# Mamba and attention on one core: GpSimd adds scan products in pairs, and dense layers are cut and woven by weight

## The chip, the cores and the metric

One of the eight cores of a Trainium2 chip runs the whole program. The metric is the device time of one launch in microseconds (us), the median over runs.

## The reference, cut to what matters

A batch of 16 elements, each with 1152 positions (1024 image patches embedded from 29 features, 128 text tokens) of width 128. Two Mamba layers come first, then an expert attention layer.

```python
# Mamba layer, for each element; d = 256 channels, n = 16 states
xs = silu(causal_conv4(xin) + cb)
dt, Bc, Cc = split(xs @ Wx)
delta = softplus(dt @ Wdt + bdt)
hs = exp(delta * A) * hs + (delta * xs)[..., None] * Bc      # along 1152 positions
y  = sum_n(hs * Cc) + xs * Dsk
h  = layernorm(h + (y * silu(z)) @ Wo) * g + b
# then: router, three attentions with 8 heads (temporal, spatial, cross), an MLP
att = softmax(q @ k.T);  o = att @ v
```

## The kernel before, in words

Everything lies transposed, with the 128 features on the partitions and the 1152 positions along the free dimension, in float32. A step list written in Python sets the order of the work, and each of the five engine blocks (SyncE, TensorE, ScalarE, VectorE, GpSimd) walks through the same list and takes its own part of each step. Engines are tied by semaphores alone, and each one's queue is in order, so the list's order is what an engine cannot overtake.

**The pipeline.** While attention runs for element b (steps "A"), the rest of Mamba runs for element b+1 ("R"), and the head of Mamba for element b+2 ("H"). `PROLOGUE` and `SECOND_HEAD` start this with Mamba alone, `BODY` is a hardware loop of 14 passes, `LAST_BODY` has no head, `EPILOGUE` has attention alone. `M_ORDER` (from `mamba_order`) is cut at `SPLIT` into head and rest.

**Stages of a pass.** `beside` writes them out: *first* (norms, router, projections), the first maxima (`t_tops`, alone), the first exponentials (`t_exps`), second maxima (`s_tops`), second exponentials (`s_exps`), *turn*, third maxima (`c_tops`), third exponentials (`c_exps`), *end* (MLP). `woven` merges the attention steps of a stage with a stretch of Mamba steps, in such a way that both lists are used up in the same proportion, by the weights that `weight` gives to each step. A maximum's unit is two TensorE matmuls of 512 columns (L754) into a ring of two pairs of PSUM banks, and one VectorE reduction (L1187); an exponential's unit is two score matmuls (L780), one ScalarE activation (L966), and half of the value matmuls (L798).

**The scan.** A layer has 48 steps: 16 states n times three thirds k of 384 positions, for both halves u of the channels. Step r: TensorE broadcasts B's row (L673, "pick"), VectorE multiplies it with delta*xs (step "drive", L1098), ScalarE makes two decays (L859), VectorE runs two `tensor_tensor_scan` (L1109), GpSimd copies the last column for the next third (L1250, in two thirds of the steps) and multiplies the state by C (L1255), and TensorE adds the product onto PSUM with an identity (`accumulate`, L597, two float32 matmuls for each step, two records each). Products live in a ring of 4 (`state`); TensorE comes `LAG` = 2 steps behind; SyncE loads C's rows (L502) three steps ahead. After 16 steps, "gate" (L1118) multiplies by silu(z).

**The dense layers.** "conv" (12 matmuls for each u), "dbc", "dt", "z", "cen" go through `dense` (L579), three chunks of 384 columns one behind the other, as one step with weight 1.9. "small" and "delta" (L1075 to L1088) are the pieces of softplus that VectorE does around ScalarE's logarithm. "load" brings tokens, text and positions into `xs`, and waits until `xs` is free: after "cen" of the second layer.

```python
        i = 0 if at[1] >= len(second) or (at[0] < len(first) and done[0] / total[0] <= done[1] / total[1]) else 1
    order = woven(first, rest[SPLIT:place("scan", 0, 40)]) + t_tops
    order += woven(s_tops, rest[place("sums", 0):second])
    order += woven(c_tops, rest[place("sums", 1):] + head[:ENTRY])
    order += woven(c_exps, head[ENTRY:place("scan", 0, 14)])
```

## Time and profile before

| | us |
|---|---|
| median of 3 runs | 16826.47 (16818.27 to 16828.23) |
| the profiled execution | 16810.22, its span 16808.4 |
| PE busy | 12885.5 (77%), mean granted clock 0.891 |
| DVE busy | 10709.9 (64%) |
| ACT busy | 7110.8 (42%) |
| POOL busy | 3090.7 (18%) |
| DMA queue of the kernel | 676.42 MB, 16.8% of 16 engines |

PE is TensorE's matmuls (PEld its weight loads), DVE VectorE, ACT ScalarE, POOL GpSimd, SP SyncE. Shares are of the whole span, over stages that have different limits. PEclk in the rows is the granted TensorE clock as a share of full speed. A row of a group gives busy us and mean ns of one instruction, then, behind the bar, the idle time of the engine just before them and what ended it. DVE's recorded time of an instruction includes any time for which it was held up after it had been issued.

### The profile page before, as it was taken

To read this page: it belongs to the slowest core of one execution; us is meant where nothing else is said; L and a number is where in the kernel's file an instruction comes from. 1 tells how busy PE (TensorE), PEld (TensorE's weight loads), DVE (VectorE), ACT (ScalarE), POOL (GpSimd) and SP (SyncE) were. 2 spreads that over 40 slices of the span, in tenths; PEclk is the share of its full clock that TensorE was granted. 3 is DMA by queue.
4 is the path that set the end of the run, shared out by engine and by line. 5 is a ranking of instruction groups with operands and counts; after the bars stand their busy time and mean duration, and the time that the engine had idled before them with its cause. 6 is when DMAs were issued, how large, how long until landed. Compare 5 with 4: busy or idle time off the path is not lost. (4 is left out here: it accounts for less than half of the span.)

```text
span 16808.4 us, 198320 instructions
## 1 busy us (share of the span) xinstructions
PE 12885.5 (77%) x62344; PEld 5574.0 (33%) x62344; DVE 10709.9 (64%) x12274; ACT 7110.8 (42%) x10099; POOL 3090.7 (18%) x2596
## 2 busy tenths in 40 slices
PE   5577777777778777787777877777777777877777
PEld 2233333333333333333333333333333333333232
DVE  6766575665756667666675656657666575666743
ACT  2234444344444434454345443444434444443434
POOL 2312221111211112111122211222111121111200
PEclk7788988989889898898889989899898888988989
DMA  1111211112111121111212111121111211112110
GB/s 39 48 39 39 58 36 39 39 34 56 39 47 33 31 54 39 47 38 30 49 39 56 39 35 40 39 58 36 41 39 32 55 39 47 34 33 51 38 39 16
DMA packets 378568, 690.30 MB, mean 41 GB/s; under 512 B 51888, under 2 KB 250544, under 8 KB 373760
## 3 DMA queue, kind: packets, MB, share of 16 engines
q1 hardware_dynamic: 377440, 676.42, 16.8%
q8 instruction: 566, 9.27, 0.2%
q14 instruction: 562, 4.60, 0.1%
HBM read 567.09 MB, written 106.46 MB: 40 GB/s over the span
## 5 line engine op out<-in xcount | busy, mean ns | idle before, releaser
L1187 DVE TENSOR_REDUCE max<-PS 128x2 f32<-128x768 f32 (+2 forms) x4608 | 3984.3, 919 | 1903.8 <-PE PS L754 1578.4
L754 PE MATMUL PS<-k_stack,big 128*128 128x512 bf16 x9216 | 3121.0, 439 | 1856.4 <-DVE max L1187 1491.6
L966 ACT ACTIVATE big<-PS 128x768 f32<-128x768 f32 (+2 forms) x4608 | 3396.9, 784 | 1522.9 <-PE PS L780 1174.1
L1255 POOL TENSOR_TENSOR ring<-ring 128x768 f32<-128x768 f32 x1536 | 2801.4, 1824 | 3240.3 <-DVE ring L1109 3076.9
L597 PE MATMUL PS<-ring,W 128*128 128x384 f32 x6144 | 2509.2, 532 | 53.3 <-POOL ring L1255 35.5
L1109 DVE TENSOR_TENSOR_SCAN ring<-ring,last 128x384 f32<-128x384 f32 x2048 | 2302.2, 1164 | 307.4 <-ACT ring L859 179.1
L780 PE MATMUL PS<-big,k_stack 128*128 128x384 bf16 (+2 forms) x9216 | 2139.4, 329 | 222.8 <-ACT big L966 108.5
L859 ACT ACTIVATE ring<-delta,a_neg 128x384 f32<-128x384 f32 x3072 | 1713.0, 608 | 1342.4 <-DVE ring L1109 1068.4
L1098 DVE TENSOR_TENSOR ring<-dx,PS 128x768 f32<-128x768 f32 x1536 | 1438.4, 936 | 1122.6 <-PE PS L673 1122.3
L754 PEld LDWEIGHTS PS<-k_stack,big 128*128 128x128 bf16 x9216 | 670.6, 102 | 4177.0 <-DVE max L1187 3427.2
L798 PE MATMUL PS<-big,v_aug 128*32 128x384 f32 (+2 forms) x18432 | 1931.4, 493 | 17.7 <-ACT big L966 17.7
L1250 POOL COPY last<-ring 128x2 f32<-128x2 f32 x1024 | 206.0, 201 | 8984.3 <-DVE ring L1109 8984.3
L597 PEld LDWEIGHTS PS<-ring,W 128*128 128x128 f32 x6144 | 1236.0, 208 | 630.0 <-issue 126.1
L780 PEld LDWEIGHTS PS<-big,k_stack 128*128 128x128 bf16 x9216 | 659.6, 98 | 2225.9 <-ACT big L966 1401.7
L673 PE MATMUL PS<-bc_parts,CB 96*128 96x384 bf16 x1504 | 529.1, 352 | 973.5 <-DVE ring L1098 915.5
L1109 DVE TENSOR_TENSOR_SCAN ring<-ring 128x384 f32<-128x384 f32 x1024 | 1136.9, 1151 | 188.4 <-ACT ring L859 161.7
L956 ACT ACTIVATE a_t<-PS 12x1024 bf16<-12x1024 f32 x192 | 121.7, 634 | 1815.8 <-PE PS L766 1815.3
L798 PEld LDWEIGHTS PS<-big,v_aug 128*32 128x32 f32 x18432 | 371.8, 109 | 786.0 <-issue 634.2
L1213 DVE TENSOR_TENSOR heads_o<-heads_o,PS 128x1024 f32<-128x1024 f32 x192 | 143.4, 748 | 738.0 <-PE PS L815 737.9
L673 PEld LDWEIGHTS PS<-bc_parts,CB 96*128 96x128 bf16 x1504 | 154.1, 102 | 1352.0 <-DVE ring L1098 1220.4
L579 PE MATMUL PS<-h_pad,conv_wi 128*128 128x384 f32 x1536 | 522.5, 497 | 9.8 <-ACT xs L882 3.9
L869 ACT ACTIVATE ring<-PS 128x1152 f32<-128x1152 f32 x48 | 54.2, 1130 | 1122.2 <-PE PS L579 1122.2
(174 smaller groups left out, 10353.5 us busy)
## 6 DMA issues: line engine op xcount, KB each, us to landing
ring<-c_dram SPq DMA_DIRECT2D x1536, 192.0 KB, 3.0
parts_dram<-parts SPq DMA_DIRECT2D x288, 288.0 KB, 2.8
k_stack<-parts_dram SPq DMA_DIRECT2D x576, 144.0 KB, 5.1
big<-parts_dram SPq DMA_DIRECT2D x576, 144.0 KB
big<-params SPq DMA_DIRECT2D x16, 3084.0 KB, 11.0
h_dram<-ring SPq DMA_DIRECT2D x16, 576.0 KB, 2.8
hA<-h_dram SPq DMA_DIRECT2D x16, 576.0 KB, 3.8
big<-zero_dram SPq DMA_DIRECT2D x32, 288.0 KB
```

Of the source, the lines that this page charges most:

```text
L579: x = mm(PS[0:rows, c, 0:C3], lhsT, rhs[:, c * C3:(c + 1) * C3], start=(i == 0), stop=(i == len(pairs) - 1))
L597: x = mm(PS[:, u, 0:C3], identf, state[:, r % RING, u, :], start=(n == 0), stop=(n == NS - 1))
L673: mm(PS[:, 2, 0:C3], pick[:, n, :], bc_parts[0:96, k * C3:(k + 1) * C3], start=True, stop=True).then_inc(S["b_bcast"], 1)
L754: x = mm(dst, q_stack[:, r, 2 * p + j, qb * P:(qb + 1) * P], k_stack[:, r, 2 * p + j, k0:k0 + WIDE], start=True, stop=not diag)
L780: x = mm(PS[:, base + j, s:C3], k_stack[:, r, h, kb * P:(kb + 1) * P], q_stack[:, r, h, qc * C3 + s:(qc + 1) * C3], start=True, stop=not diag)
L798: x = mm(PS[32 * h:32 * h + 32, VALUE, s:C3], v_aug[:, kb, 4 * (q % 2) + h, :], wts[:, (n + h // 2) % 4, h % 2, s:C3], start=(kb == 0), st ...
L859: x = A(decay[:, r % 2, u, :], delta[:, u, k * C3:(k + 1) * C3], ACT.Exp, scale=a_neg[:, col:col + 1])
L966: A(wts[:, n % 4, :, s:C3], PS[:, bank(step):bank(step) + 2, s:C3], ACT.Exp, scale=HD ** -0.5).then_inc(S[READ[step]], 1)
L1098: tt(state[:, r % RING, :, :], dx[:, :, k * C3:(k + 1) * C3], PS[:, 2, 0:C3].unsqueeze(1).broadcast_to([P, U, C3]), ALU.mult).then_inc(S[" ...
L1109: x = nc.vector.tensor_tensor_scan(state[:, r % RING, u, :], decay[:, r % 2, u, :], state[:, r % RING, u, :], 0.0 if k == 0 else last[:, u ...
L1187: reduce(max3[:, qb, 2 * p:2 * p + 2, c], PS[:, b0:b0 + 2, off:off + cols], AX.X, ALU.max).then_inc(S[READ[("max", q, i)]], 1)
L1255: add(state[:, r % RING, :, :], state[:, r % RING, :, :], c, ALU.mult).then_inc(S["out_ready"], 1)
```

## The change

1. **Pairs.** After the product of an odd step, GpSimd adds the product of the even step before it (a second `tensor_tensor` of 128x768, after a wait on its own product) and signals `pair_ready`. `accumulate` runs for pairs only: half as many identity matmuls. `drive` of an even step r now waits for the pair r-4, r-3 on GpSimd, of an odd step for TensorE's sum of that pair.
2. **Pieces.** cen, z, dbc and dt are three steps each in the list, conv six for each u (two taps of a third); `SPACE` gives Mamba steps weights of their own.
3. **Where stretches lie.** `SPLIT` goes from scan 24 to scan 18. In the loop: *first* has scans 18 to 33 beside it and 34 to 38 behind it; the first exponentials have scans 39 to 47 and the first layer's sums, gate and norm; the second maxima start with the affine step of layer 1; *turn* has scans 27 to 43 beside it and 44 to 47 behind it; the third maxima have the second layer's end and the head up to "bc_parts"; dt, abs, log, small, z, delta ("half of the first" layer) and scans 0 to 5 lie beside the third exponentials, scans 6 to 17 beside *end*.
4. **small.** VectorE keeps the comparison, ScalarE makes three passes of 1152 columns for each u, GpSimd the multiplication and the subtraction.
5. **load** goes into `m_t1` and `bc_rest` instead of `xs`, directly behind "sums" of the second layer, and waits for `y_sum` alone.

```diff
+PIECES = dict(cen=CH, conv=2 * CH, z=CH, dbc=CH, dt=CH)
+SPACE = dict(cen=2.0, conv=1.3, z=0.65, dbc=1.3, dt=0.65, cen_copy=2.4, dev=0.6, silu_x=1.4, silu_z=1.4, dt_rows=2.5, bc_mid=1.4,
+             abs=3.5, log=2.5, affine=1.4, var=1.2, spread=1.2, emb=2.0, first=0.5, emb_add=0.6, rstd=0.8, norm=0.6,
+             bc_rest=0.6, bc_parts=0.6, small=1.0, delta=0.6, gate=0.6)
...
-    return order + [("affine", L), ("sum",)]
+    steps = []
+    for s in order + [("affine", L), ("sum",)]:
+        steps += [("chunk", s, c) for c in range(PIECES.get(s[0], 0))] or [s]
+    return steps
...
-ENTRY = place("scan", 0, 0)
-SPLIT = place("scan", 0, 24)
+HALF = place("chunk", ("dt", 0, 0), 0)
+SPLIT = place("scan", 0, 18)
...
-    order = woven(first, rest[SPLIT:place("scan", 0, 40)]) + t_tops
-    order += woven(t_exps, rest[place("scan", 0, 40):place("sums", 0)])
-    order += woven(s_tops, rest[place("sums", 0):second])
+    norm_done, second, tail = place("affine", 1), place("scan", 1, 0), place("sums", 1) + 1
+    order = woven(first, rest[SPLIT:place("scan", 0, 34)]) + rest[place("scan", 0, 34):place("scan", 0, 39)] + t_tops
+    order += woven(t_exps, rest[place("scan", 0, 39):norm_done])
+    order += woven(s_tops, rest[norm_done:second])
     order += woven(s_exps, rest[second:place("scan", 1, 27)])
-    order += woven(turn, rest[place("scan", 1, 27):place("sums", 1)])
-    order += woven(c_tops, rest[place("sums", 1):] + head[:ENTRY])
+    order += woven(turn, rest[place("scan", 1, 27):place("scan", 1, 44)]) + rest[place("scan", 1, 44):tail - 1]
+    order += woven(c_tops, rest[tail - 1:tail] + head[:1] + rest[tail:] + head[1:HALF])
...
-    order += woven(c_exps, head[ENTRY:place("scan", 0, 14)])
-    return order + woven(end, head[place("scan", 0, 14):SPLIT])
+    order += woven(c_exps, head[HALF:place("scan", 0, 6)])
+    return order + woven(end, head[place("scan", 0, 6):SPLIT])
...
-                        sp.wait_ge(S["m_full"], at(em, "m_full", SLOT[("cen", L)] + 1 - PER["m_full"]))
+                        sp.wait_ge(S["y_sum"], at(em, "y_sum", 0))
...
+                        taps = range(c % 2 * TAPS // 2, (c % 2 + 1) * TAPS // 2)
+                        x = dense([(conv_wi[:, l, j, u * P:(u + 1) * P], h_pad[:, j:j + T]) for j in range(TAPS)], c // 2, steps=taps)
...
-                        if r >= LAG:
-                            pe.wait_ge(S["out_ready"], at(em, "out_ready", r1 - LAG + 1))
+                        if r >= LAG and (r - LAG) % 2 == 1:
+                            pe.wait_ge(S["pair_ready"], at(em, "pair_ready", (r1 - LAG + 1) // 2))
...
+                        A(m_t1, dx[:, u, :], ACT.Identity, scale=-0.5, bias=1.0)
+                        A(m_t2, dx[:, u, :], ACT.Identity, bias=1.0).then_inc(S["one_plus"], 1)
+                        act.wait_ge(S["one_plus"], at(em, "one_plus", 2 * l + u + 1))
+                        A(m_t2, m_t2, ACT.Identity, bias=w("minus")).then_inc(S["small_in"], 1)
...
-                        if r >= RING:
-                            dve.wait_ge(S["y_sum"], at(em, "y_sum", r1 - RING + 1))
+                        if r >= RING and r % 2 == 0:
+                            dve.wait_ge(S["pair_ready"], at(em, "pair_ready", (r1 - RING) // 2 + 1))
+                        elif r >= RING:
+                            dve.wait_ge(S["y_sum"], at(em, "y_sum", (r1 - RING) // 2 + 1))
...
+                        if r % 2 == 1:
+                            pool.wait_ge(S["out_ready"], at(em, "out_ready", r1 + 1))
+                            add(state[:, r % RING, :, :], state[:, r % RING, :, :], state[:, (r - 1) % RING, :, :], ALU.add
+                                ).then_inc(S["pair_ready"], 1)
+                    elif what == "small":
+                        l, u = step[1:]
+                        pool.wait_ge(S["small_in"], at(em, "small_in", 2 * l + u + 1))
+                        add(m_t1, m_t1, dx[:, u, :], ALU.mult)
+                        add(m_t2, m_t2, dx[:, u, :], ALU.subtract).then_inc(S["small_ready"], 1)
```

## Rows read from the trace of the kernel before

**Rows 1.** The page's costliest groups: GpSimd's products, TensorE's sums of them.
```profile
L1255 POOL TENSOR_TENSOR ring<-ring 128x768 f32<-128x768 f32 x1536 | 2801.4, 1824 | 3240.3 <-DVE ring L1109 3076.9
L597 PE MATMUL PS<-ring,W 128*128 128x384 f32 x6144 | 2509.2, 532 | 53.3 <-POOL ring L1255 35.5
```

**Rows 2.** Windows by stage: us, busy PE PEld DVE ACT POOL, clock, DMA.
```profile
6980.60:7082.40 101.80, 56.65 (x210) 36.16 (x211) 71.29 (x87) 37.02 (x55) 31.47 (x24) 0.75 0.47 119
7082.40:7146.50 64.10, 47.56 (x227) 15.46 (x226) 56.79 (x80) 1.50 (x3) 0.00 (x0) 0.98 0.10 16
7146.50:7230.00 83.50, 76.17 (x582) 32.69 (x581) 30.80 (x39) 62.76 (x100) 14.52 (x8) 0.98 0.25 54
7230.00:7405.50 175.50, 131.29 (x462) 51.61 (x462) 127.95 (x149) 32.88 (x33) 0.00 (x0) 0.84 0.09 16
7405.50:7550.20 144.70, 136.47 (x826) 52.85 (x826) 91.51 (x95) 114.86 (x173) 55.09 (x54) 0.96 0.19 49
7550.20:7629.20 79.00, 54.57 (x203) 31.58 (x200) 74.55 (x73) 27.67 (x48) 37.25 (x25) 0.91 0.42 88
7629.20:7818.40 189.20, 130.60 (x418) 50.35 (x417) 126.33 (x149) 33.68 (x33) 4.41 (x2) 0.82 0.05 13
7818.40:7939.90 121.50, 112.62 (x745) 38.15 (x749) 43.24 (x52) 98.80 (x144) 28.08 (x28) 0.97 0.07 22
7939.90:8007.00 67.10, 52.04 (x235) 36.12 (x227) 39.69 (x48) 35.90 (x49) 22.55 (x21) 0.97 0.15 48
```

**Rows 3.** The tile hA: its loads, one for each element.
```profile
L510 SPq DMA_DIRECT2D hA<-h_dram x16: 320/337/432, 800.7 to 16086.2; - x16
```

**Rows 4.** Timeline of the prologue: start us, us, engine.
```profile
149.43 1.81 POOL L1255 TENSOR_TENSOR ring<-ring 128x768 f32<-128x768 f32 x1
...
149.87 3.02 DVE L1109 TENSOR_TENSOR_SCAN ring<-ring 128x384 f32<-128x384 f32 x2
...
152.82 0.92 DVE L1098 TENSOR_TENSOR ring<-dx,PS 128x768 f32<-128x768 f32 x1
...
153.40 1.81 POOL L1255 TENSOR_TENSOR ring<-ring 128x768 f32<-128x768 f32 x1
```

**Rows 5.** Sources L1109 and L1255: shortest, median, longest ns.
```profile
L1109 DVE TENSOR_TENSOR_SCAN ring<-ring,last x2048: 918/997/2201, 193.7 to 15820.8; 128x384 f32<-128x384 f32 x187
...
L1255 POOL TENSOR_TENSOR ring<-ring x1536: 1799/1814/2850, 133.5 to 15824.4; 128x768 f32<-128x768 f32 x192
```

**Rows 6.** Windows: second and third maxima of the last element, without Mamba.
```profile
16305.20:16416.30 111.10, 78.11 (x296) 22.46 (x293) 100.31 (x121) 2.62 (x5) 0.00 (x0) 0.97 0.11 15
16555.70:16654.10 98.40, 69.53 (x225) 12.96 (x223) 95.41 (x114) 1.46 (x3) 0.00 (x0) 0.94 0.04 6
```

**Rows 7.** Timeline of the third maxima: a convolution's block, the tokens.
```profile
7726.20 7.91 PE L579 MATMUL PS<-h_pad,conv_wi 128*128 128x384 f32 x24
...
7734.58 5.28 DVE L1187 TENSOR_REDUCE max<-PS 128x2 f32<-128x768 f32 x6 [7.15 <-PE PS L754]
...
7686.75 0.96 DVE L1187 TENSOR_REDUCE max<-PS 128x2 f32<-128x768 f32 x1 [11.81 <-PE PS L754]
```

**Rows 8.** Groups by line in the third maxima, and in the second (last row).
```profile
L1187 DVE TENSOR_REDUCE max<-PS 128x2 f32<-128x768 f32 x108 | 97.2, 952 | 61.8 <-PE PS L754 61.5
...
L1078 DVE TENSOR_TENSOR ring<-ring,dx 128x1152 f32<-128x1152 f32 x2 | 2.7, 1358 | 0.1
...
L1076 DVE TENSOR_SCALAR ring<-dx 128x1152 f32<-128x1152 f32 x2 | 1.5, 751 | 0.0
...
L903 ACT ACTIVATE dx<-ring 128x1152 f32<-128x1152 f32 x2 | 2.3, 1162 | 0.0
...
L1187 DVE TENSOR_REDUCE max<-PS 128x2 f32<-128x768 f32 x108 | 96.7, 952 | 42.2 <-PE PS L754 42.0
```

**Rows 9.** Timeline of VectorE: the first maxima's start.
```profile
7082.44 0.42 DVE L1187 TENSOR_REDUCE max<-PS 128x2 f32<-128x256 f32 x1 [15.12 <-PE PS L757]
```

**Rows 10.** Windows of line L597 alone in the second exponentials.
```profile
7405.50:7550.20 144.70, 36.95 (x100) 18.66 (x100) 0.96 0.19 49
```

More of the change, by code:

```diff
@@ L197 @@
 for _s in M_ORDER:
-    if _s[0] in SLOT_STEPS:
+    _s = _s[1] if _s[0] == "chunk" else _s
+    if _s[0] in SLOT_STEPS and _s not in SLOT:
         SLOT[_s] = len(SLOT)
@@ L207, in weight @@
     what = step[0]
+    if what == "chunk":
+        return SPACE[step[1][0]]
+    if what in SPACE:
+        return SPACE[what]
     if what == "scan":
@@ L267 @@
 EPILOGUE = of("A", A_ORDER)
-M_STEPS = dict(rstd=3, small=2, delta=3)
+M_STEPS = dict(rstd=3, small=1, delta=3)
 HEAD_M_STEPS = sum(M_STEPS.get(s[0], 0) for s in M_ORDER[:SPLIT])
@@ L575, in program, with dense @@
             def program(order, elements):
-                def dense(pairs, rows=P):
-                    for c in range(CH):
-                        for i, (lhsT, rhs) in enumerate(pairs):
-                            x = mm(PS[0:rows, c, 0:C3], lhsT, rhs[:, c * C3:(c + 1) * C3], start=(i == 0), stop=(i == len(pairs) - 1))
+                def dense(pairs, c, rows=P, steps=None):
+                    for i, (lhsT, rhs) in enumerate(pairs):
+                        if steps is not None and i not in steps:
+                            continue
+                        x = mm(PS[0:rows, c, 0:C3], lhsT, rhs[:, c * C3:(c + 1) * C3], start=(i == 0), stop=(i == len(pairs) - 1))
                     return x
@@ L602, in program @@
                 for who, step in order:
+                    c = None
+                    if step[0] == "chunk":
+                        step, c = step[1:]
                     what = step[0]
@@ L636, in program @@
                         l, u = step[1:]
-                        if u == 0:
-                            if l == 0:
+                        if c == 0:
+                            if u == 0 and l == 0:
                                 pe.wait_ge(S["m_read"], taken(em, ("spread", 0)))
-                            else:
+                            elif u == 0:
                                 pe.wait_ge(S["affined"], at(em, "affined", l))
-                        pe.wait_ge(S["m_read"], at(em, "m_read", SLOT[step]))
@@ L643, in program @@
-                        dense([(conv_wi[:, l, j, u * P:(u + 1) * P], h_pad[:, j:j + T]) for j in range(TAPS)]).then_inc(S["m_full"], 1)
+                            pe.wait_ge(S["m_read"], at(em, "m_read", SLOT[step]))
+                        taps = range(c % 2 * TAPS // 2, (c % 2 + 1) * TAPS // 2)
+                        x = dense([(conv_wi[:, l, j, u * P:(u + 1) * P], h_pad[:, j:j + T]) for j in range(TAPS)], c // 2, steps=taps)
+                        if c == 2 * CH - 1:
+                            x.then_inc(S["m_full"], 1)
@@ L648, in program @@
                     elif what == "dbc":
                         l = step[1]
-                        pe.wait_ge(S["m_read"], taken(em, ("conv", l, 1)))
-                        dense([(wx[:, l, u, :], xs[:, u, :]) for u in range(U)], SR).then_inc(S["m_full"], 1)
+                        if c == 0:
+                            pe.wait_ge(S["m_read"], taken(em, ("conv", l, 1)))
+                        x = dense([(wx[:, l, u, :], xs[:, u, :]) for u in range(U)], c, SR)
+                        if c == CH - 1:
+                            x.then_inc(S["m_full"], 1)
@@ L677, in program @@
                         l = step[1]
-                        for r in range(STEPS - LAG, STEPS):
-                            pe.wait_ge(S["out_ready"], at(em, "out_ready", STEPS * l + r + 1))
-                            accumulate(l, r)
+                        pe.wait_ge(S["pair_ready"], at(em, "pair_ready", STEPS * (l + 1) // 2))
+                        accumulate(l, STEPS - 1)
                     elif what == "lcen":
@@ L1113, in program @@
                         l, k = step[1:]
[L1114 removed]
+                        dve.wait_ge(S["y_sum"], at(em, "y_sum", (STEPS * l + NS * (k + 1)) // 2))
                         if k == 0:
@@ L1255, in program @@
                         add(state[:, r % RING, :, :], state[:, r % RING, :, :], c, ALU.mult).then_inc(S["out_ready"], 1)
+                        if r % 2 == 1:
+                            pool.wait_ge(S["out_ready"], at(em, "out_ready", r1 + 1))
+                            add(state[:, r % RING, :, :], state[:, r % RING, :, :], state[:, (r - 1) % RING, :, :], ALU.add
+                                ).then_inc(S["pair_ready"], 1)
+                    elif what == "small":
+                        l, u = step[1:]
+                        pool.wait_ge(S["small_in"], at(em, "small_in", 2 * l + u + 1))
+                        add(m_t1, m_t1, dx[:, u, :], ALU.mult)
+                        add(m_t2, m_t2, dx[:, u, :], ALU.subtract).then_inc(S["small_ready"], 1)
                     elif what == "sum":
@@ L1339, in pack @@
     parts["masks"] = masks
+    parts["minus"] = np.full((P, 1), -1.0, np.float32)
     parts["eps"] = np.full((P, 1), EPS, np.float32)
```

64 lines of the change are left out of this document (35 added, 29 removed).

## The prediction

> **What bounds the kernel now.** I read the page first. GpSimd multiplies 1536 products at 1.82 us, and TensorE spends 2509 us in 6144 records to add them up [rows 1]. The change gives GpSimd 768 more operations and takes half of TensorE's away, some 1255 us of its busy time. Whether that is time depends on the stage, so next come the windows of one pass of the loop [rows 2]; their edges are the first and last reduction or exponential of a stage. No share of the whole span helps: exponentials run with TensorE at 91 to 94% (76.17 of 83.5, 136.47 of 144.7, 112.62 of 121.5), *turn* with VectorE at 94% (74.55 of 79), and the second and third maxima, 175.5 and 189.2 us, with neither engine full (131 and 128, 131 and 126). The loads of hA give the period, (16086.2 - 800.7) / 15 = 1019 us for 14 loop passes and the last body, and 800.7 us of prologue [rows 3].
>
> **The step of the scan.** The prologue shows it with nothing beside it [rows 4]: GpSimd's product starts at 149.43, VectorE is given its two scans at 149.87, ends them 3.02 us later, drives the next step in 0.92, and the next product starts at 153.40: 3.97 us a step. By its source a scan takes 0.918 at the shortest and 2.201 at the longest, and GpSimd's product is 1.80 to 1.81 with one extreme at 2.85 [rows 5]. So the scan is held while GpSimd works: two scans at 1.0 after the product's end make up the 3.02, and the outlier of GpSimd is 1.81 + 1.0, the same thing the other way round. The two never overlap; a scan (1.0) starts some 0.2 us before the product's recorded end (149.43 + 1.81 = 151.24, against 152.89 - 1.95 = 150.94). The drive, with one operand in PSUM, is not held.
>
> That is the price of the change. An addition of the same size takes 1.8 as well, and from before to behind the scans between which it falls it holds VectorE 1.65 to 1.8 us for each two steps: 0.83 us a step, 3.97 becomes 4.8. From below the price is 0 (where TensorE is late anyway), from above 1.82 + a handoff of 0.4 (from 152.89 to 153.40) for each pair, 1.1 a step. I take 0.83, the nearest case of rows 4.
>
> The Trainium skill (SBUF — State Buffer, "SBUF: two separate sides") says that VectorE operations with two SBUF inputs and GpSimd share a pair of ports under an exclusive lock for a whole instruction. The trace agrees but for the last 0.2 us; by the rule as it stands the price would be 0.91 a step and the sum below some 90 us higher.
>
> **The maxima.** Without Mamba the second takes 111.1 and the third 98.4 us, VectorE-bound (100.31 and 95.41 busy) [rows 6]; Mamba adds 64 and 91. A block of 24 records of a convolution holds TensorE 7.91 us, and the reduction behind it waits 7.15; the one behind the tokens' load waits 11.81 [rows 7]. Over the stages reductions have 42.2 and 61.8 us of idle time before them [rows 8]. A chunk of two taps takes 7.91 / 6 = 1.32 us, of which the ring hides what it hid of the block, 0.76: 0.56 each, if enough maxima lie between two. Two blocks then cost 6.7 instead of 14.3, or 14.3 again where nothing is hidden; I take 9.
>
> Second maxima: -5.3 for conv; -8.4 for small, which has four VectorE operations fewer (2 x (2 x 0.75 + 2 x 1.36), [rows 8]); gate, norm, out-projection and their statistics go to the first exponentials, VectorE 3 and waits 11 by the same measure; dbc, dt and z in pieces -5. Together -33: 175.5 to 142.5. The bounds are -12 (only the VectorE work that leaves) and -54 (all 42.2 of idle as well).
>
> Third maxima: -3.8 for conv; -21 of VectorE for small and delta, which go to the third exponentials (per u three operations at 0.75, two and three at 1.36, a predicated copy at 1.4); their dt and z waits -10; the tokens' wait of 11.8 to 2, as the load now starts behind "sums", a whole norm before "emb"; cen and dbc in pieces -4. Together -48.5: 189.2 to 141. Bounds -31 (what leaves, with its waits) and -83 (21 and all 61.8 of idle). On SyncE the three loads now stand ahead of the store of h ("sum") and the store of C; both wait for work that ends later than the loads' issue, so nothing is late by it.
>
> **Where scans set the pace.** *first* [rows 2]: VectorE waits 15.1 us before the first maximum, for the stacks' DMAs [rows 9]; the part before is 86 us with 16 scans, 5.4 each, more than 4.8, but attention's own steps with two SBUF inputs are held too; I add 7 (bounds 0 and 16 x 0.83 = 13). Then five scans alone, 24 less 3 in which they overlap the weave, fill the 15 and go 6 beyond; their C loads queue on SyncE behind the stacks, worth 2. Together +15. The first maxima stay at 64.
>
> *turn*: 21 scans at 3.76 (79 / 21), in which VectorE's 6% idle hides nothing: 21 x 0.83 = +18 (bounds +8 and +24).
>
> Second exponentials: 27 scans need 27 x 4.8 = 130 us of the lock chain; TensorE's 136.5 lose half of L597, 36.95 / 2 [rows 10], and go to 118; ScalarE has 114.9. Chain at 130 with 5% of coupling: 136, -9 (bounds 126, which is TensorE at its 94%, and 146).
>
> First exponentials: nine scans for eight, -5.7 of TensorE for half of L597, + 11 for cen and its statistics, 82 at 91%: 91, +7.5.
>
> Third exponentials: scans 14 to 6, ScalarE 98.8 - 9 + 3 passes for each u of abs, relu and exp (7), log 2.3, small 3 x 2 x 1.16 = 7, silu 2.3, some five table loads at 1.28 [rows 2, 8]: 115, at 93% 124. +2.5, and up to +15: ScalarE waits here in small for GpSimd and VectorE, with exponentials queued behind it. *end*: 12 scans for 10, +2.
>
> **The sum.** One pass: +15 + 0 + 7.5 - 33 - 9 + 18 - 48.5 + 2.5 + 2 = -45.5; 14 passes -637. The last body has no head, so its third maxima gain 4 alone: +15 + 7.5 - 33 - 9 + 18 - 4 = -5.5. The prologue, nothing to cover it: 114 scans x 0.83 = +95, six scans fewer -24, small over ScalarE and GpSimd instead of VectorE some +4 in each of six places, +24 (bounds +10 and +40; 1152 columns on GpSimd are 1.81 x 1.5 = 2.7 us): +95. In all -548. From the profiled 16810 that is 16262; the median stands 16 above that run: 16280.
>
> **Rivals.** A difference under 0.2%, 34 us, can't be told from none.
>
> *TensorE is held for pairs* (ends slower). At every odd scan step TensorE waits for a pair, with scores and maxima queued behind. Where both scans slip in before the addition, the pair is up to 1.8 us late. Some 44 pairs of a pass lie beside work: all late by 1.8 is +79 a pass, 16280 + 15 x 79 = 17460. It decides from 0.8 us a pair (548 / (15 x 44)). For it: TensorE is the fullest engine in the exponentials. Against: TensorE is two steps behind, and a TensorE that is late itself finds the pair ready. 0.17.
>
> *Pieces hide nothing.* Each chunk holds the reductions as its share of the block did, and only work that leaves a stage counts: -12 and -31 instead of -33 and -48.5, +38.5 a pass for the two, 16280 + 14 x 38.5 + 21 = 16840, no difference or just slower. For it: a ring of two. Against: the 0.76 hidden behind every block. 0.15.
>
> *The lock is hidden.* Steps beside attention (5 to 8 us apart in *first* and the exponentials) have room: *first* +6, *turn* +8, second exponentials at 126: -29 a pass more, 16280 - 430 = 15850. For it: VectorE is at 63% (91.51 of 144.7) in the second exponentials. Against: the chain of 130 is latency, not share. 0.15.
>
> **How the numbers follow.** The forecast 0.50, its own range 16000 to 16600 (the maxima's bounds, 15 us a pass either way, and 0.1 us a step); 0.03 is left for the rest. The range for all: 15850 to 16950. Faster by over 34 us: 0.50 + 0.15 + 0.07 of the second rival + 0.02, with a little of the first, 0.76; slower 0.14 of the first, 0.06 of the second, 0.20; same 0.04.
>
> **What would show it.** Right: in the prologue 9.6 us for two steps and scans of up to 2 us in both; *turn* near 97; reductions idle for some 25 and 30 us instead of 42 and 62; no 11.8 wait at the tokens; L597 with half its records. Wrong: additions recorded over 2.8 us everywhere, or TensorE idle before L597 by hundreds of us, released by GpSimd; exponentials longer than before with TensorE under 80%; or maxima stages still over 165 us.

## The result, and the profile after

The changed kernel takes 16760.42 us (median of 5 runs, 16730.15 to 16766.47) against 16826.47 us of the kernel before beside it: a ratio of 0.9964, with a 95% interval of 0.9953 to 0.9975. It is faster by 0.4%, small but clear of the noise, where 3.2% were forecast; 16760 lies inside the stated range of 15850 to 16950, far from its centre. The profiled execution has a span of 16728.3 us, 80 less than before.

The windows of one pass, by the same edges as [rows 2] (stretch, us, busy us of PE, PEld, DVE, ACT and POOL with their counts, granted clock, DMA share, GB/s):

```profile
6979.90:7093.30 113.40, 64.65 (x202) 40.33 (x202) 96.76 (x103) 42.65 (x65) 56.05 (x41) 0.67 0.46 110
7093.30:7156.50 63.20, 45.78 (x223) 14.83 (x224) 56.72 (x81) 1.51 (x3) 7.12 (x4) 1.00 0.10 26
7156.50:7255.30 98.80, 85.78 (x634) 40.90 (x636) 38.77 (x48) 68.55 (x107) 26.97 (x14) 0.97 0.23 48
7255.30:7401.10 145.80, 111.23 (x398) 42.38 (x390) 119.10 (x136) 35.86 (x34) 10.88 (x4) 0.87 0.11 19
7401.10:7538.50 137.40, 120.17 (x775) 42.55 (x774) 116.43 (x96) 113.71 (x173) 84.16 (x67) 0.98 0.21 54
7538.50:7635.20 96.70, 55.31 (x156) 31.73 (x156) 85.04 (x73) 27.51 (x47) 61.73 (x37) 0.67 0.34 72
7635.20:7768.80 133.60, 106.85 (x389) 43.02 (x389) 104.61 (x129) 15.88 (x16) 5.07 (x3) 0.91 0.03 11
7768.80:7922.80 154.00, 125.99 (x724) 37.65 (x728) 34.56 (x39) 119.32 (x153) 27.87 (x19) 0.84 0.04 13
7922.80:7997.00 74.20, 54.19 (x213) 37.85 (x205) 56.59 (x54) 40.84 (x54) 39.62 (x31) 0.80 0.17 49
```

The loads of hA give the period, as in [rows 3]: (16008.5 - 905.9) / 15 = 1006.8 us instead of 1019.0, and a prologue of 905.9 instead of 800.7.

```profile
L522 SPq DMA_DIRECT2D hA<-h_dram x16: 319/337/431, 905.9 to 16008.5; - x16
```

The second and third maxima, which [rows 2] had at 175.5 and 189.2 us, are at 145.8 and 133.6. The third exponentials went from 121.5 to 154.0, the first from 83.5 to 98.8. The table holds means over passes 2 to 14 of each profiled execution, worked out from the first and last reduction or exponential of each stage, since the passes of one kernel differ in a stage by up to 6 us (the third exponentials of the changed kernel take 148.9 to 154.0). By that scatter, differences between two means of under some 1.5 us say little (an estimate).

| stage, us | before | forecast | after |
|---|---|---|---|
| first | 102.6 | +15 | 113.6 |
| first maxima | 64.2 | 0 | 63.4 |
| first exponentials | 83.9 | +7.5 | 100.8 |
| second maxima | 174.5 | -33 | 143.2 |
| second exponentials | 143.0 | -9 | 136.8 |
| turn | 79.8 | +18 | 96.6 |
| third maxima | 189.2 | -48.5 | 133.7 |
| third exponentials | 121.5 | +2.5 | 152.0 |
| end | 67.9 | +2 | 73.3 |
| sum | 1026.5 | -45.5 | 1013.3 (-13.2) |
| prologue | 800.7 | +95 | 905.9 (+105.2) |

So 32.3 us of a pass are missing, 14 times over: 452 of the 468 us between forecast and profiled span. Of the 32.3, the third exponentials are 28.0, the first 9.4, *end* 3.4; the third maxima give 7.0 more than forecast.

Two groups of the page: TensorE's sums of products, and GpSimd's additions (mean 2137 ns, where its products of the same size have 1839).

```profile
L610 PE MATMUL PS<-ring,W 128*128 128x384 f32 x3072 | 1641.2, 667 | 129.0 <-DVE ring L1137 81.8
...
L1297 POOL TENSOR_TENSOR ring<-ring 128x768 f32<-128x768 f32 x768 | 1641.0, 2137 | 60.2
```

The identity matmuls have half their records, 3072 for 6144, but not half their time: 1641 us for 2509, 667 ns each for the 532 of [rows 1]. The third column from the end in the windows says why: the granted clock of *turn* is 0.67, a mix of the two levels (1.2 and 2.4 GHz), where it was 0.91, and of the whole program 0.854, where it was 0.891. A TensorE with less to do between scan steps got the lower level more often.

**The step of the scan** came out nearly as worked out. The prologue's timeline again (start, us, engine):

```profile
148.46 1.80 POOL L1294 TENSOR_TENSOR ring<-ring 128x768 f32<-128x768 f32 x1
...
148.90 4.58 DVE L1148 TENSOR_TENSOR_SCAN ring<-ring 128x384 f32<-128x384 f32 x2
...
150.34 2.33 POOL L1297 TENSOR_TENSOR ring<-ring 128x768 f32<-128x768 f32 x1
153.40 0.92 DVE L1137 TENSOR_TENSOR ring<-dx,PS 128x768 f32<-128x768 f32 x1
...
153.98 1.80 POOL L1294 TENSOR_TENSOR ring<-ring 128x768 f32<-128x768 f32 x1
```

GpSimd's product starts at 148.46, its addition is handed over at 150.34 and recorded with 2.33 us instead of 1.8; the two scans in front of VectorE last 4.58 instead of the 3.02 of [rows 4]. One scan slipped in between product and addition, and the other waited for the addition's end. From product to product it is 153.98 - 148.46 = 5.52 us here, against 3.97; the step after it, which has no addition, takes 3.97 again, so two steps take 9.5 us, where 9.6 were forecast. All 48 steps of the first layer take 216.4 us for 181.7, 0.72 us a step against a forecast 0.83.

### The profile page after: what moved, and what is told of

Its sections match the earlier page's. It is cut to its first block and busy times, and to the rows that moved or that the text cites. A ratio compares the mean times of both kernels' runs of the same rounds, so it can differ in the third digit from the quotient of the medians.

```text
span 16728.3 us, 192504 instructions
## 1 busy us (share of the span) xinstructions
PE 12319.0 (74%) x59272; PEld 5301.0 (32%) x59272; DVE 11463.8 (69%) x12018; ACT 7432.0 (44%) x10376; POOL 5120.1 (31%) x3492
## 3 DMA queue, kind: packets, MB, share of 16 engines
q1 hardware_dynamic: 377440, 676.42, 16.8%
## 5 line engine op out<-in xcount | busy, mean ns | idle before, releaser
L785 PE MATMUL PS<-k_stack,big 128*128 128x512 bf16 x9216 | 2893.7, 411 | 1198.8 <-DVE max L1226 1089.1
L1294 POOL TENSOR_TENSOR ring<-ring 128x768 f32<-128x768 f32 x1536 | 2824.0, 1839 | 1888.1 <-DVE ring L1148 1648.4
L1148 DVE TENSOR_TENSOR_SCAN ring<-ring,last 128x384 f32<-128x384 f32 x2048 | 2844.8, 1428 | 251.0 <-DVE ring L1137 124.0
L811 PE MATMUL PS<-big,k_stack 128*128 128x384 bf16 (+2 forms) x9216 | 2238.1, 341 | 707.1 <-ACT big L1009 565.3
L829 PE MATMUL PS<-big,v_aug 128*32 128x384 f32 (+2 forms) x18432 | 2020.4, 513 | 23.8 <-ACT big L1009 22.1
L705 PE MATMUL PS<-bc_parts,CB 96*128 96x384 bf16 x1504 | 584.1, 388 | 1665.3 <-DVE ring L1137 1663.7
L610 PE MATMUL PS<-ring,W 128*128 128x384 f32 x3072 | 1641.2, 667 | 129.0 <-DVE ring L1137 81.8
L1302 POOL TENSOR_TENSOR ring<-ring,dx 128x1152 f32<-128x1152 f32 x64 | 167.5, 2617 | 5108.4 <-ACT ring L946 5108.4
L1297 POOL TENSOR_TENSOR ring<-ring 128x768 f32<-128x768 f32 x768 | 1641.0, 2137 | 60.2
L1148 DVE TENSOR_TENSOR_SCAN ring<-ring 128x384 f32<-128x384 f32 x1024 | 1560.0, 1563 | 79.6 <-ACT ring L890 41.4
L610 PEld LDWEIGHTS PS<-ring,W 128*128 128x128 f32 x3072 | 771.9, 258 | 509.5 <-issue 310.0
L705 PEld LDWEIGHTS PS<-bc_parts,CB 96*128 96x128 bf16 x1504 | 161.3, 107 | 2098.3 <-DVE ring L1137 1049.0
L1120 DVE TENSOR_TENSOR ring<-ring 128x1152 f32<-128x1152 f32 x64 | 86.6, 1353 | 951.3 <-POOL ring L1303 951.3
```

The costliest lines, as they stand in the source:

```text
L610: x = mm(PS[:, u, 0:C3], identf, state[:, r % RING, u, :], start=(n == 1), stop=(n == NS - 1))
L705: mm(PS[:, 2, 0:C3], pick[:, n, :], bc_parts[0:96, k * C3:(k + 1) * C3], start=True, stop=True).then_inc(S["b_bcast"], 1)
L785: x = mm(dst, q_stack[:, r, 2 * p + j, qb * P:(qb + 1) * P], k_stack[:, r, 2 * p + j, k0:k0 + WIDE], start=True, stop=not diag)
L811: x = mm(PS[:, base + j, s:C3], k_stack[:, r, h, kb * P:(kb + 1) * P], q_stack[:, r, h, qc * C3 + s:(qc + 1) * C3], start=True, stop=not diag)
L829: x = mm(PS[32 * h:32 * h + 32, VALUE, s:C3], v_aug[:, kb, 4 * (q % 2) + h, :], wts[:, (n + h // 2) % 4, h % 2, s:C3], start=(kb == 0), st ...
L1148: x = nc.vector.tensor_tensor_scan(state[:, r % RING, u, :], decay[:, r % 2, u, :], state[:, r % RING, u, :], 0.0 if k == 0 else last[:, u ...
```

## The experiments

Means of the stages as above, for the changed kernel and the twelve experiments (us; "1m" first maxima, "1e" first exponentials):

| kernel | median | ratio (95%) | prologue | first | 1e | 2m | 2e | turn | 3m | 3e | end |
|---|---|---|---|---|---|---|---|---|---|---|---|
| after | 16760 | 0.9964 | 905.9 | 113.6 | 100.8 | 143.2 | 136.8 | 96.6 | 133.7 | 152.0 | 73.3 |
| e1 | 16715 | 0.9947 (0.9930-0.9963) | 865.7 | 113.7 | 100.4 | 152.9 | 137.2 | 96.5 | 133.6 | 144.9 | 71.9 |
| e2 | 16631 | 0.9902 (0.9886-0.9919) | 908.9 | 113.6 | 99.3 | 145.0 | 136.6 | 96.6 | 164.3 | 113.7 | 73.4 |
| e3 | 16524 | 0.9832 (0.9815-0.9848) | 815.5 | 115.7 | 107.1 | 143.1 | 144.2 | 80.6 | 130.9 | 152.5 | 69.4 |
| e4 | 17079 | 1.0164 (1.0148-1.0181) | 893.6 | 108.9 | 81.1 | 173.5 | 138.1 | 95.3 | 187.9 | 117.4 | 71.4 |
| e5 | 16687 | 0.9927 (0.9912-0.9943) | 908.3 | 113.5 | 101.1 | 144.4 | 137.1 | 96.6 | 133.7 | 148.3 | 72.0 |
| e6 | 16420 | 0.9773 (0.9760-0.9786) | 813.9 | 115.6 | 105.5 | 143.0 | 144.1 | 80.8 | 162.4 | 114.0 | 68.3 |
| e7 | 16333 | 0.9722 (0.9708-0.9735) | 847.5 | 115.8 | 100.9 | 143.5 | 136.9 | 83.9 | 161.6 | 114.7 | 68.7 |
| e8 | 16632 | 0.9894 (0.9879-0.9910) | 854.4 | 119.9 | 101.0 | 143.6 | 135.0 | 93.7 | 131.7 | 151.8 | 70.5 |
| e9 | 16259 | 0.9680 (0.9667-0.9693) | 828.0 | 117.1 | 99.5 | 143.0 | 135.0 | 83.5 | 160.0 | 114.1 | 68.8 |
| e10 | 16705 | 0.9945 (0.9930-0.9960) | 907.7 | 113.6 | 103.7 | 146.2 | 136.2 | 96.6 | 133.6 | 144.4 | 73.0 |
| e11 | 16733 | 0.9957 (0.9942-0.9972) | 909.3 | 113.6 | 83.7 | 158.6 | 136.8 | 96.5 | 133.6 | 152.8 | 73.9 |
| e12 | 16299 | 0.9701 (0.9686-0.9716) | 825.7 | 116.5 | 84.4 | 159.7 | 137.2 | 84.1 | 161.2 | 114.2 | 68.4 |

Ratios are to the kernel before, run beside each (medians 16796 to 16806; 16826 beside the changed kernel). The theory at the start: the 28 us of the third exponentials come from ScalarE's passes of the dense half, which stand in rows ("trains") between exponentials. Its rivals: the route of "small" over three engines; pairs that hold TensorE. In the diffs below, as above, "..." marks lines left out.

### e1: small on VectorE again

```diff
-                        m_step(ts(e_small, dx[:, u, :], SMALL_E, None, ALU.is_lt))
+                        ts(e_small, e, SMALL_E, None, ALU.is_lt)
+                        ts(m_t1, e, -0.5, 1.0, ALU.mult, ALU.add)
+                        m_step(ts(m_t2, e, 1.0, 1.0, ALU.add, ALU.subtract))
+                        tt(m_t1, m_t1, e, ALU.mult)
+                        m_step(tt(m_t2, m_t2, e, ALU.subtract))
```

> The changed kernel with 'small' wholly on VectorE again, all else kept. Theory 'trains': the third exponentials take 152 us instead of the 124 forecast, since ScalarE's passes of the dense half stand in trains between exponentials, TensorE idles behind them and its clock falls; then six passes of 1.16 us less take 7 to 10 us off this stage (152 to about 143), the second maxima gain nothing or lose up to 8, the prologue falls by 15 to 30, and the whole goes to 16620 to 16760. Rival 'route': the excess of 28 us is the waits between ScalarE, GpSimd and VectorE for small; then the stage falls to about 124 and the whole to about 16370.

16715 us. The third exponentials fell by 7.1 us, not to 124, so the route is not the 28 us. The stage in one pass:

```profile
7744.70:7889.90 145.20, 121.18 (x724) 36.47 (x728) 43.63 (x47) 112.85 (x147) 18.20 (x15) 0.87 0.05 13
```

ScalarE has 112.85 us instead of 119.32, 6.5 less for 7.1 of stage. The second maxima took 9.7 back, a little more than the 8 allowed for. The prologue fell by 40 us, more than the 15 to 30 expected: 13.4 for each of its three passes through a layer's dense part, where the prediction had put 8: on ScalarE, small stands behind the logarithm's two passes, on VectorE it ran beside them.

### e2: the whole head beside the third maxima

```diff
-HALF = place("chunk", ("dt", 0, 0), 0)
+HALF = place("scan", 0, 0)
```

> The changed kernel with the whole head up to the first scan beside the third maxima; beside the third exponentials only scans 0 to 5. Theory 'trains': third exponentials 152 to about 112 to 116, third maxima 134 to 150 to 156 (VectorE 13 more, pieces of dt and z 6), net -16 to -24 a pass, the whole 16420 to 16540. Rival 'pairs': TensorE is held at scan steps for pairs in the exponentials; then the stage stays at 140 or more and the whole is above 16800.

16631 us. Third maxima and third exponentials in one pass:

```profile
7597.80:7762.50 164.70, 124.21 (x407) 52.24 (x414) 119.42 (x140) 40.21 (x38) 15.48 (x7) 0.81 0.04 11
7762.50:7875.90 113.40, 102.20 (x699) 29.86 (x703) 20.61 (x28) 90.90 (x128) 17.48 (x15) 0.94 0.04 14
```

The exponentials fell by 38.3 us to 113.7, while ScalarE's busy time in them fell by 28.4 (119.32 to 90.90). The maxima took back 30.6, where 16 to 22 were expected, so that the whole missed its 16420 to 16540. A pass is 7.7 us shorter, so putting the half behind the third maxima lost time; "pairs" as the cause of the 152 is out, as they are all still there.

### e3 and e4: the change without pairs, and pairs alone

```diff
-                        if r % 2 == 1:
-                            pool.wait_ge(S["out_ready"], at(em, "out_ready", r1 + 1))
-                            add(state[:, r % RING, :, :], state[:, r % RING, :, :], state[:, (r - 1) % RING, :, :], ALU.add
-                                ).then_inc(S["pair_ready"], 1)
```

The waits and counts that the change had altered go with it; e4 is the same hunk put into the kernel before.

> The changed kernel without the pairs (every product summed by TensorE as before), pieces and places kept. Theory 'lock': each scan step costs 0.72 us less where scans set the pace: prologue 906 to about 825, turn 97 to about 80, first 114 to about 103, second exponentials 137 to about 145, third exponentials within 5 us of 152; the whole about 16400. Rival 'TensorE relieved': pairs are worth more in the exponentials than they cost in the scans, and the whole is 16800 or more. Rival 'held for pairs': the third exponentials fall to 130 or less.

> The kernel before with the pairs alone (one stretch of code changed, no pieces, nothing moved). Theory 'lock': prologue 801 to about 887, turn 80 to 97, first 103 to about 112, second exponentials 143 to 136, first and third exponentials a few us less; together +12 to +15 a pass, the whole 17050 to 17130. Rival 'TensorE relieved': below 16830.

16524 and 17079 us: pairs cost 236 us in the one kernel (1.3% by the ratios, 222) and 275 in the other. In e4 the prologue is 93 us longer than in the kernel before, *first* 6.3 and *turn* 15.5, and the second exponentials are 4.9 shorter. In e3 the second and third exponentials of one pass are:

```profile
7286.80:7430.90 144.10, 133.46 (x826) 51.83 (x826) 89.69 (x95) 114.34 (x173) 55.07 (x54) 0.99 0.19 49
7642.70:7795.70 153.00, 127.16 (x732) 38.79 (x736) 34.16 (x39) 119.20 (x153) 22.42 (x16) 0.85 0.04 13
```

TensorE has 133.46 us of work in the second exponentials without pairs and 120.17 with them, and the stage is 144.2 and 136.8: here pairs pay. In the third it is 152.5 and 152.0: they do nothing. TensorE does wait for them, as the source of GpSimd's addition shows in the changed kernel (recorded durations, and who waited for it):

```profile
L1297 POOL TENSOR_TENSOR ring<-ring x768: 1798/2330/2827, 150.3 to 15746.9; 128x768 f32<-128x768 f32 x192
...
  PEld PS L705: 707.4, 178
...
  DVE ring L1137: 58.9, 14
```

A wait of 707 us in 178 places lies ahead of the pick (L705), released by GpSimd's addition. Taking the pairs out (e3) changed the third exponentials by 0.5 us, so this wait is not what made them long.

One expectation of e3 failed, and with it the 16400 of the whole: *first* was to fall to 103, but takes 115.7, 2 more than with pairs. Its end in one pass, GpSimd and then TensorE:

```profile
6967.98 5.33 POOL L1293 TENSOR_TENSOR ring<-ring 128x768 f32<-128x768 f32 x3 [14.13 <-DMA ring<-c_dram]
```

```profile
6969.93 0.48 PE L705 MATMUL PS<-bc_parts,CB 96*128 96x384 bf16 x1 [11.82 <-POOL ring L1293]
```

GpSimd's product waits 14.1 us for C's rows. TensorE, whose next sum needs that product, stands 11.8 us before its pick, and the first maxima are queued behind it. SyncE issues these loads behind those of attention's stacks, at 6956.47, and they land 11.4 us later, while the median of C's loads is 3.0. In the whole run GpSimd's product waits 212.5 us for C's rows in 18 places, in the changed kernel 146.2 in 15, in the kernel before 67.6 in 15. So with the five scans put behind the stacks, taking the pairs out of *first* brings nothing: this wait comes in their place.

### e5: TensorE kept busy behind ScalarE's rows

```diff
+                    if who == "H" and what in ("abs", "log", "small", "silu_z") and group[0]:
+                        for j in range(FILL):
+                            mm(PS[32 * (j % 4):32 * (j % 4) + 32, VALUE, 0:C3], zeros[:, :], CB[:, 0:C3], start=False, stop=False)
```

`FILL` is 20, `zeros` a tile of zeros, and `group[0]` says that value sums are open. What made me try it is this stretch of the changed kernel, ScalarE first, TensorE below:

```profile
7810.51 2.47 ACT L1009 ACTIVATE big<-PS 128x768 f32<-128x768 f32 x3 [0.22 <-PE PS L811]
7812.99 1.28 ACT L951 ACT_TABLE_LOAD   x1
7814.29 2.21 ACT L951 ACTIVATE ring<-dx 128x1152 f32<-128x1152 f32 x2
7816.52 1.28 ACT L1009 ACT_TABLE_LOAD   x1
7817.82 1.51 ACT L1009 ACTIVATE big<-PS 128x768 f32<-128x768 f32 x2
7819.54 0.81 ACT L1009 ACTIVATE big<-PS 128x768 f32<-128x768 f32 x1 [0.21 <-PE PS L811]
7821.81 1.51 ACT L1009 ACTIVATE big<-PS 128x768 f32<-128x768 f32 x2 [1.46 <-PE PS L811]
```

```profile
7811.55 1.02 PE L811 MATMUL PS<-big,k_stack 128*128 128x384 bf16 x4
7812.50 0.85 PE L829 MATMUL PS<-big,v_aug 128*32 128x384 f32 x8
7813.29 0.50 PE L811 MATMUL PS<-big,k_stack 128*128 128x384 bf16 x2
7818.68 0.82 PE L811 MATMUL PS<-big,k_stack 128*128 128x384 bf16 x2 [4.90 <-ACT big L1009]
7819.44 1.51 PE L829 MATMUL PS<-big,v_aug 128*32 128x384 f32 x8
7820.88 1.46 PE L811 MATMUL PS<-big,k_stack 128*128 128x384 bf16 x4
```

ScalarE loads a table (L951), takes two logarithms, loads the exponential's table again: 4.8 us. TensorE has both of its bank pairs full by 7813.8 and idles 4.90 us. Then value matmuls that had taken 0.85 us for eight take 1.51, scores 1.46 for four instead of 1.02, and ScalarE, which had exponentials with 0.2 us between them, waits 1.46 for its next: the granted clock, 1.00 as a mean of 7791 to 7802, is 0.70 in 7813 to 7824, so that for more than half of that stretch it stood at the lower of its two levels, 1.2 GHz, behind the idle time.

> The changed kernel, with 20 matmuls of a zero matrix (128x32 by 128x384, bf16, added to the open value sums, which they leave as they are) on TensorE at each place where abs, log, small or silu_z of the head stands beside the third exponentials. Theory 'clock': behind each train of ScalarE passes TensorE has idled for 3 to 5 us, runs at the lower clock level for some microseconds, and that is what makes 152 us out of the 136 that exponentials alone (102) plus ScalarE's added passes (34) would take; with TensorE busy the granted clock of the stage rises from 0.84 to 0.93 or more and the stage falls to 138 to 145, the whole by 100 to 200 us, though TensorE has more to do. Rival 'trains alone': the stage stays at 150 or grows by up to 10, since only ScalarE's time counts.

16687 us, and in one pass:

```profile
7757.30:7905.80 148.50, 125.73 (x844) 39.24 (x848) 34.81 (x40) 119.20 (x153) 27.92 (x19) 0.89 0.05 13
```

The mean clock of the stage over passes 2 to 14 went from 0.86 to 0.89 and its length from 152.0 to 148.3, though TensorE had 120 records more. The changed kernel's own passes agree: six whose clock is 0.84 take 153.4 to 154.0 us, three with 0.89 take 149.9. So the clock is a part, and the expected 138 to 145 was not reached. But 3.7 us is a lower bound for it. Six of seven places were filled, each fill lasts 1.0 to 1.8 us, behind which TensorE idles again for up to 4.1 us, and 0.93, the clock at which the theory was to be judged, was never reached. How much of the stage a clock of 0.94, as in e2, would give back was not tested.

### e6 and e7: what adds up

e6 is e3 with e2's line. e7 is e2's line and pairs in some steps only:

```diff
+def paired(l, r):
+    return r >= 38 if l == 0 else r < 28
```

> The changed kernel without pairs and with the whole head up to the first scan beside the third maxima. If the two effects add up (16524 without pairs; -8 a pass for the half moved back): 16400 to 16430. If the saving depended on pairs: 16480 or more.

> As e6, but with pairs in the steps beside the first exponentials (38 to 47 of layer 0) and the second (0 to 27 of layer 1), where TensorE is the fullest engine. Theory: first exponentials 107 to 101, second 144 to 137, prologue + 38 x 0.72 = 27, the rest as e6: 16200 to 16260. Rival 'lock everywhere': the pairs cost there as well, 16450 or more.

e6 took 16420 us, as the two effects added. e7 took 16333: the exponentials gave the 4.6 and 7.2 us, but *turn* lost 3.1, which I did not trace, and the prologue 33.6 instead of 27, so that the gain was 88 and not the 160 to 220 expected.

### e8 and e9: VectorE adds the pairs

```diff
+                def pair_sum(l, q):
+                    dve.wait_ge(S["out_ready"], at(em, "out_ready", STEPS * l + q + 1))
+                    tt(state[:, q % RING, :, :], state[:, q % RING, :, :], state[:, (q - 1) % RING, :, :], ALU.add).then_inc(S["pair_ready"], 1)
...
+                        if r % 2 == 0 and r > 0:
+                            pair_sum(l, r - 1)
```

e8 does this in the changed kernel, e9 for e7's steps.

> The changed kernel with the pairs added by VectorE (a tensor_tensor of 128x768 behind the next step's scans) instead of GpSimd. Theory 'lock': GpSimd's addition costs 1.45 us a pair since the scans are held for it; VectorE's own takes about 0.95, so a step gets 0.25 us shorter, prologue 906 to 875 to 882, turn 97 to about 91, the whole 16600 to 16680. Rival 'VectorE is the bound': its own addition costs more than GpSimd's, the whole is above 16760.

> As e7 (half moved back, pairs beside the first and second exponentials alone), with VectorE adding those pairs. From e8 a pair on VectorE cost 0.36 us in the scan's chain, against 1.45 on GpSimd: prologue 847 to about 822 to 828, the second exponentials 137 to 135, turn 84 to 81; the whole 16333 to 16240 to 16290. If beside other work the place of the addition makes no difference: 16305 to 16333.

e8 took 16632, 128 us less than the changed kernel (0.7% by the ratios). Its prologue's timeline (L1081 is the addition):

```profile
151.90 0.93 DVE L1081 TENSOR_TENSOR ring<-ring 128x768 f32<-128x768 f32 x1
...
152.15 0.73 POOL L1297 COPY last<-ring 128x2 f32<-128x2 f32 x1 [1.83 <-DVE ring L1152]
152.75 0.94 DVE L1141 TENSOR_TENSOR ring<-dx,PS 128x768 f32<-128x768 f32 x1
153.02 1.80 POOL L1302 TENSOR_TENSOR ring<-ring 128x768 f32<-128x768 f32 x1
```

The addition takes 0.93 us, starts as the scans end, and GpSimd's small copy is held for it (0.73 instead of 0.19), which shows the lock from the other side. Two steps of the prologue take 8.49 us (product at 153.02 to the second after it, at 161.51), against 9.50 with GpSimd's addition and 7.95 with none (e3): a pair costs the chain 0.54 us on VectorE and 1.55 on GpSimd. *first*, though, is 6.3 us longer than in the changed kernel: VectorE's addition waits 7.8 us there for a product, and the product 12.7 us for C's rows. The Trainium skill (GPSIMD Engine Reference, "4.1 Engine selection") puts elementwise work on VectorE, as GpSimd is about twice as slow with two inputs; 0.93 against 1.81 us agrees, and e8's gain goes its way.

e9 took 16259 us, 3.2% below the kernel before (0.9680, 0.9667 to 0.9693) and faster than both kernels of this case; it is the best of the study.

### e10: the same passes, not in a row

```diff
-PIECES = dict(cen=CH, conv=2 * CH, z=CH, dbc=CH, dt=CH)
+PIECES = dict(cen=CH, conv=2 * CH, z=CH, dbc=CH, dt=CH, abs=3)
...
+        if s[0] == "small":
+            steps += [("chunk", s, c) for c in range(3)]
```

> The changed kernel with abs and small on ScalarE as three steps each, exponentials between the passes instead of three passes in a row; the same passes, the same work on every engine. Theory 'trains': TensorE has room for two units only, so a pass of 1.2 us is hidden and a row of 3.5 isn't; with the rows cut the third exponentials fall from 152 to 140 to 146 and the granted clock of the stage rises over 0.88. Rival 'every us of ScalarE counts': e1 took 6.5 us of ScalarE away and gained 7.1, e2 28 and gained 38; then the stage stays within 3 us of 152.

16705 us; one pass of the stage:

```profile
7760.30:7905.40 145.10, 120.88 (x724) 35.88 (x728) 34.42 (x39) 118.27 (x153) 27.89 (x19) 0.88 0.05 13
```

ScalarE has 118.27 us instead of 119.32, and the stage fell from 152.0 to 144.4, the clock is 0.88 in this pass: 7.6 us were the rows as such, the clock that they cost included. That is inside what "trains" expected, and still 30.7 over e2's 113.7: most of the excess comes with the half of the layer itself, and the rows are the smaller part. It is not shown to be ScalarE's time alone. The half brings ScalarE 27.4 us, and TensorE about 13 (its matmuls for dt and z, 7.4 and 6.4 us in the changed kernel's pass), and no run here adds one without the other. Only e1 changes ScalarE's work and not TensorE's, and its price was 1.1 for one. The second maxima, where layer 1's pieces stand, lost 3.0 us, and the first exponentials, which have none of these passes, 2.9; that was not followed up.

### e11 and e12: the first norm back beside the second maxima

```diff
-    norm_done, second, tail = place("affine", 1), place("scan", 1, 0), place("sums", 1) + 1
+    norm_done, second, tail = place("sums", 0), place("scan", 1, 0), place("sums", 1) + 1
```

> The changed kernel with the first layer's sums, gate, out-projection and norm beside the second maxima again, not the first exponentials. The exponentials' price as the third showed it, 1.1 to 1.4 us for each us added: first exponentials 101 to 82 to 86. The second maxima take back VectorE's 3 us and the waits for pieces of cen and statistics: 143 to 155 to 162. Net -5 to +5 a pass, the whole 16690 to 16830. If the norm is cheaper in the maxima as the half was: under 16690.

> As e9, with the first layer's sums, gate and norm beside the second maxima as in e11. e11 gained nothing in a pass (-17 and +15) and 20 us in the last body: if that adds to e9, 16225 to 16245. If the clock's place in the first exponentials (0.93 there now) also recovers, first exponentials 100 to 83 and second maxima 143 to 156, the whole 16180 to 16220. Slower than 16260 if the second maxima lose more than 17.

e11 took 16733; first exponentials and second maxima of one pass:

```profile
7163.90:7247.60 83.70, 72.63 (x572) 30.63 (x570) 35.30 (x42) 63.31 (x102) 25.96 (x14) 0.98 0.24 56
7247.60:7405.90 158.30, 121.67 (x456) 50.92 (x455) 123.28 (x141) 39.57 (x37) 11.39 (x4) 0.88 0.10 17
```

The norm costs 17.1 us in the exponentials (100.8 against 83.7) and 15.4 in the maxima (158.6 against 143.2); a pass is 0.6 us shorter, and the profiled span is no shorter (16733.1 against 16728.3). The 20 us that e12's expectation gave to the last body were misread: its two stages together are 244.9 against 245.9. On top of e9 (e12) the same line cost 40 us, 16299 where 16180 to 16245 was expected: second maxima 16.7 worse for 15.1 gained, second exponentials 2.2 worse. Why was not found out.

## Why the prediction was right or wrong

**The step that failed** is the term of the third exponentials: "115, at 93% 124. +2.5, and up to +15". ScalarE's time was counted nearly rightly (115; measured 119), but then divided by 93%, about the share at which TensorE, the fullest engine, had been busy before. That takes the added work to overlap as well as the old work had. It didn't: the stage took 152.0 us, with ScalarE busy for 119.32 and TensorE for 125.99 of the 154.0 of one pass, 77 and 82%. A share doesn't say what an added us costs. The rows to take were two stages with different work: without Mamba the same exponentials, in the kernel before, are

```profile
16653.90:16755.60 101.70, 95.25 (x679) 26.86 (x683) 3.17 (x10) 85.02 (x116) 0.00 (x0) 0.97 0.00 1
```

so from there to [rows 2] 13.8 us more of ScalarE (98.80 - 85.02), with 17.4 more of TensorE (112.62 - 95.25), had cost 19.8 us (121.5 - 101.7), 1.4 for each us of ScalarE. By that price 115 gives 101.7 + 1.4 x 30 = 144. e1 found 1.1 for one with TensorE's work left as it was, e2 1.35 with TensorE's beside it. Of the 38 us that e2 took out, e10 puts 7.6 on rows of passes, and e5 at least 3.7 on TensorE's clock, which overlap; how the remaining 30 divide between ScalarE's and TensorE's share of the half stays open. The bound "+15" was too narrow too (+30.5 came), and the waits it was given for (small's route) were the wrong reason.

**The first exponentials**: "82 at 91%" is the same step. TensorE's 82 were 85.8, and the norm alone cost 17.1 us (e11) for its 13 of TensorE and 5 of ScalarE; forecast +7.5, measured +16.9. *end* came out at +5.4 for +2: the term counted two more scans and put the pairs at nothing, and without pairs (e3) the stage is 3.9 us shorter.

**The scan's step**: right in mechanism, 0.72 for 0.83 us; *turn* +16.8 for +18, the second exponentials -6.2 for -9. That pairs cost more than they bring was in the sum, and e3 and e4 confirm it. The prologue's scans gave +82 for +95 (114 x 0.72), six scans fewer -24 as forecast, small's places 40 for 24. The rest, some 7 us, lies in the stretches without scans: they sum to 346 us in e1, which has small's old route, and to 340 in the kernel before. The clock is lower there (0.65 over the first 600 us, 0.80 over the first 615 before), which fits, but was not tested.

*first*, +11.0 for +15, was near by luck. The pairs alone gave +6.3 (e4) for the 7 of the lock, but the new places without pairs gave +13.1 already (e3), where the sum had 8 for them: the wait for C's rows, put down as 2, is 14.1 us in the pass shown for e3, 12.2 to 14.5 in the others.

**The maxima**: -31.3 for -33 and -55.5 for -48.5. Pieces do hide what blocks didn't, though less than these sums say. Idle time before reductions, third and second maxima:

```profile
L1226 DVE TENSOR_REDUCE max<-PS 128x2 f32<-128x768 f32 x108 | 96.8, 951 | 29.7 <-PE PS L785 29.4
```

```profile
L1226 DVE TENSOR_REDUCE max<-PS 128x2 f32<-128x768 f32 x108 | 97.0, 951 | 18.2 <-PE PS L785 17.8
```

29.7 and 18.2 us, where [rows 8] had 61.8 and 42.2 and the prediction 30 and 25. The tokens' wait of 11.8 is gone, the longest is 5.5. Part of this fall is work that left the stages. e2 has the whole half beside the third maxima again, and e11 the norm beside the second; the Mamba steps are then those of the kernel before. Their rows, third maxima of e2, second of e11:

```profile
L1226 DVE TENSOR_REDUCE max<-PS 128x2 f32<-128x768 f32 x108 | 98.1, 953 | 42.0 <-PE PS L785 40.9 <-remote 0.7
```

```profile
L1226 DVE TENSOR_REDUCE max<-PS 128x2 f32<-128x768 f32 x108 | 97.0, 952 | 25.4 <-PE PS L785 25.3
```

The second maxima of e11 are 15.9 us shorter than before (158.6 for 174.5), with 4.7 less of VectorE's work (127.95 - 123.28): some 11 us are what the pieces and the new weights hide. The third of e2 are 24.9 shorter (164.3 for 189.2), with 6.9 less of VectorE's work (126.33 - 119.42) and up to 11.8 for the tokens: 6 or more. Pieces and weights were not tried one without the other.

**The rivals.** "TensorE is held for pairs": the wait exists (707 us), but at 79 us a pass it would have been seen in e3, which changed a pass by 6.4 us in all. "Pieces hide nothing" is refuted by e11's second maxima. "The lock is hidden" was wrong in *turn* (+16.8; the rival had +8) and in the second exponentials (136.8; the rival had 126); in *first* taking the pairs out brought nothing (e3). No rival had the mechanism that decided: work moved out of a stage of maxima, where VectorE was to pay for it, into one of exponentials, where ScalarE and TensorE feed each other, and cost more there than it had saved. With it the sum reads: pieces and places gain 1.7% (e3), though the half behind the third maxima costs 108 us of what they could (14 x 7.7), and the pairs take 1.3% back.

## What to carry to other kernels

Price moved work by the slope between two stages of the trace that differ in that work, and not by dividing its busy time by a share. Here, where two engines feed each other through two buffers, an added us of ScalarE cost 1.1 with TensorE's work unchanged (e1) and 1.35 to 1.4 with TensorE's part beside it, and the norm, mostly TensorE's work, cost 17 us for 13 of TensorE and 5 of ScalarE: take the slope from work of the same kind. An elementwise helper on GpSimd costs VectorE's two-input operations most of its length (1.55 us for an addition of 1.8): before giving it half of TensorE's work, ask in which stages TensorE is what ends last, and pair only there (e7, e9). Scans put behind a batch of loads on the same queue wait for their own (14.1 us in the pass shown of *first*). Cutting dense layers into pieces between the units of a two-buffer ring, with new weights, paid some 11 us of a pass in the second maxima and 6 or more in the third; the rest of the 87 us that the two stages lost is work and waits that moved away.
